# A transformer layer with eleven places in its order of work changed: ten reordered waits, and transfers held until x has landed

**Profile.** One profiled execution on the slowest core, in us unless ns is written; L12 is line 12 of the kernel. 1 busy time (PEld: TensorE's weight loads), 2 busy tenths in 40 slices (PEclk: granted clock), 3 DMA queues, 4 the chain that ended last, 5 costly groups with the idle time before them and its releaser, 6 DMA issues.

```text
span 251.5 us, 5347 instructions; the slowest of 8 cores (249.8 to 251.5 us)
## 1 busy us (share of the span) xinstructions
PE 241.7 (96%) x1934; PEld 234.1 (93%) x1934; DVE 176.2 (70%) x393; ACT 149.0 (59%) x395; POOL 139.7 (56%) x150
## 2 busy tenths in 40 slices
PE   7799999999999999999999999998999999999995
PEld 7699979999999999999999989898999899999984
DVE  1667697778778688888977795799656775333374
ACT  2276898888887668668585593745455323333331
POOL 2345589888894626435344329786857834333320
PEclk9999999999999999999999999999999999999999
DMA  5999234255360000220200000231200001000001
GB/s 119 311 300 343 100 121 131 89 167 167 93 218 30 0 1 3 83 86 1 83 3 0 4 0 3 85 104 66 83 3 0 0 3 43 3 0 4 1 0 42
DMA packets 5786, 18.17 MB, mean 72 GB/s; under 512 B 896, under 2 KB 1408, under 8 KB 5632
## 3 DMA queue, kind: packets, MB, share of 16 engines
q1 hardware_dynamic: 5616, 17.84, 22.1%
q10 hardware_dynamic: 144, 0.00, 0.0%
HBM read 17.31 MB, written 0.52 MB: 71 GB/s over the span
## 4 chain that ended last, share of the span: by engine, by line
PE 64%; DVE 12%; POOL 11%; issue 8%; DMA 2%; ACT 2%; SPq 0%; POOLq 0%; DVEq 0%; ACTq 0%
PE ps_o L138 4%; PE ps_s L138 4%; PE ps_s L140 4%; PE ps_o L140 4%; PE ps_q L138 4%; PE ps_s L139 4%; PE ps_o L139 4%; PE ps_v L138 4%; POOL late_lo L1427 4%; PE ps_q L140 4%; PE ps_q L139 4%; PE ps_v L139 3%; PE ps_v L140 3%; PE ps_k L138 3%; PE ps_k L140 3%
## 5 line engine op out<-in xcount | busy, mean ns | idle before, releaser
L1436 POOL TENSOR_TENSOR wsum_lo<-wsum,wsum_hi 128x256 fp32r<-128x256 f32 (+1 forms) x24 | 22.3, 930 | 38.2 <-ACT wsum_hi L897 38.2
L1114 DVE TENSOR_REDUCE negmax<-ps_s 128x2 f32<-128x512 f32 x32 | 21.9, 688 | 15.6 <-PE ps_s L140 15.4
L1427 POOL TENSOR_TENSOR qk_lo<-raw_chunk,qk_hi 128x512 fp32r<-128x512 f32 x16 | 20.8, 1300 | 10.5 <-ACT qk_hi L857 10.5
L897 ACT CAST wsum_hi<-wsum 128x256 fp32r<-128x256 f32 (+1 forms) x24 | 11.5, 480 | 23.6 <-DVE wsum L1129 23.5
L1459 POOL TENSOR_TENSOR first_weighted<-glu,weightT 128x256 f32<-128x256 f32 x14 | 10.7, 768 | 25.9 <-DVE glu L1242 25.9
L880 ACT ACTIVATE probs<-ps_s,negmax 128x256 f32<-128x256 f32 x48 | 22.6, 476 | 3.3 <-DVE negmax L1114 3.3
L1427 POOL TENSOR_TENSOR vo_lo<-raw_chunk,vo_hi 128x512 fp32r<-128x512 f32 x16 | 20.8, 1301 | 4.4 <-ACT vo_hi L857 4.4
L1427 POOL TENSOR_TENSOR late_lo<-raw_chunk,late_hi 128x512 fp32r<-128x512 f32 x14 | 19.7, 1419 | 2.2 <-DVE chosen_by_rank L1207 2.2
L946 ACT CAST v_hi<-second_weighted 128x256 fp32r<-128x256 f32 x14 | 5.7, 409 | 23.7 <-POOL second_weighted L1459 22.7
L138 PE MATMUL ps_o<-values_hi,vo_hi 128*128 128x256 f32 x64 | 18.4, 288 | 0.3 <-POOL values_lo L1440 0.3
L138 PE MATMUL ps_s<-pair_hi 128*128 128x256 f32 x64 | 18.5, 288 | 0.0
(11 more groups left out here) (304 smaller groups left out, 1012.3 us busy)
## 6 DMA issues: line engine op xcount, KB each, us to landing
raw_chunk<-heads SPq DMA_DIRECT2D x15, 512.0 KB, 6.0
raw_chunk<-ffn SPq DMA_DIRECT2D x12, 512.0 KB, 3.9
mod_rest_sb<-mod_rest SPq DMA_DIRECT2D x1, 1024.0 KB, 11.8
x_sb<-x_tok SPq DMA_DIRECT2D x2, 256.0 KB, 4.4
mod_first_sb<-mod_first SPq DMA_DIRECT2D x1, 512.0 KB, 7.2
raw_chunk<-heads SPq DMA_DIRECT2D x2, 256.0 KB, 8.2
x2T<-x_chan SPq DMA_DIRECT2D x1, 512.0 KB, 12.6
yT<-y_out SPq DMA_DIRECT2D x4, 128.0 KB, 1.9
```

The source lines that it names most:

```text
L897: nc.scalar.copy(wsum_hi[:, columns(i)], flat[:, columns(i)]).then_inc(wsum_hi_ready, 1)
L1114: nc.vector.tensor_reduce(negmax[:, j * QT:(j + 1) * QT], ps_s[j][:].rearrange("p (q s) -> p q s", q=QT), AX.X, ALU.max, negate=True).then ...
L1427: nc.gpsimd.tensor_tensor(lo, source, hi.bitcast(F32), ALU.subtract).then_inc(w_lo_ready, 1)
L1436: nc.gpsimd.tensor_tensor(wsum_lo[:, columns(i)], flat[:, columns(i)], wsum_hi[:, columns(i)].bitcast(F32), ALU.subtract).then_inc(wsum_lo ...
```

**Starting point.**

| | us |
|---|---|
| median of 3 runs | 253.49 (252.95 to 253.7) |
| the profiled execution's own time | 253.27 |
| its span, on the slowest core | 251.5 |
| TensorE (PE) busy | 241.7 (96%) |
| VectorE (DVE) busy | 176.2 (70%) |
| ScalarE (ACT) busy | 149.0 (59%) |
| GpSimd (POOL) busy | 139.7 (56%) |

**Computes.**

```python
mod = (silu(c) @ wmod)                       # 6 rows per batch element: sa, ca, ga, sb, cb, gb
ga, gb = sign(.) * maximum(abs(.), 0.25)
h = layernorm(x) * (1 + ca) + sa
x = x + ga * attention(h, w_qkv, w_o)        # 16 heads of 128, S = 256, D = 256
h = layernorm(x) * (1 + cb) + sb
# ffn: FF = 896, 8 experts of rank 32, the two best of each token
for k in range(2):
    x1 = h @ W1.T + B1[e] (A1[e] h)
    x3 = h @ W3.T + B3[e] (A3[e] h)
    x2 = silu(x1) * x3
    out += (x2 @ W2.T + B2[e] (A2[e] x2)) * rw[:, k]
x = x + gb * out
```

**Patch.** One wait is added in SyncE's list: after the q/k half of head 0's chunk it waits until the second half of x has landed, and only then issues head 0's v/o half and everything behind it. The others move work within the engines' lists. ScalarE loads the Exp table ahead of its first use and the Silu table right behind the Tanh; the first split of step 0 goes behind its exponentials; the split of h2 goes ahead of the exponentials of step +7; the mask copies and the splits of the low-rank inputs interleave with the attention's values; the first late weight chunks are split under the first tile of the feed-forward part, not before it. The spreading of the first choice goes from VectorE to GpSimd, with a semaphore of its own. VectorE takes the first maximum ahead of other work, some low parts and the statistics in other places, and finishes the last tile's product ahead of its low parts. TensorE takes the first low-rank product one step later, and one down-projection product moves from the end of element 0 into the start of element 1. The diff without most of its unchanged lines:

```diff
 AFTER_STEPS = [LATE_CHUNKS[n] for n in range(1, LATE)]
-AFTER_IN_TILE = {2: AFTER_STEPS[1:3], 3: AFTER_STEPS[3:4], 4: AFTER_STEPS[4:5], 5: AFTER_STEPS[5:6], 6: AFTER_STEPS[6:]}
+AFTER_IN_TILE = {2: [], 3: AFTER_STEPS[3:4], 4: AFTER_STEPS[4:5], 5: AFTER_STEPS[5:6], 6: AFTER_STEPS[6:]}
 VECTOR_CHUNKS, POOL_AFTER_H_LO = AFTER_STEPS[1:2], AFTER_STEPS[2:3]
...
-ROUTE = 14
+ROUTE = 13
...
         h2_ready, h2_hi_ready, h2_lo_ready = sem("h2_ready"), sem("h2_hi_ready"), sem("h2_lo_ready")
+        first_spread = sem("first_choice_spread")
         logits_ready, route, gap_ready, tanh_ready = sem("logits_ready"), sem("route"), sem("gap_ready"), sem("tanh_ready")
...
                     sp.dma_start(raw[0][:, 0:QK], heads[0, :, 0:QK]).then_inc(first_qk_loaded, 16)
+                    sp.wait_ge(x_loaded[1], 16)
                     sp.dma_start(raw[0][:, QK:CHUNK], heads[0, :, QK:CHUNK]).then_inc(raw_loaded[0], 16)
...
+                pe.wait_ge(first_spread, q + 1)
                 pe.wait_ge(route, ROUTE * (q + 1))
...
                 if i == LAST_STEP_OF[0] + 8:
+                    lora_a(0, 0)
                     lora_a(0, 1)
...
                     turn_residual(0)
-                if i == LAST_STEP_OF[0] + 7:
-                    lora_a(0, 0)
             turn_masks(0)
...
                     up_first(b, 0)
+                    down_wide(b - 1, FT - 2)
                     down_low(b - 1, FT - 1)
...
                 if after:
-                    down(b, 5)
+                    down_low(b, 5)
             for f in range(FT - 3, FT):
...
-            def copy_masks(q):
+            def copy_masks(q, choices=(0, 1)):
                 act.wait_ge(mask_ready, q + 1)
-                for k in range(2):
+                for k in choices:
                     nc.scalar.copy(masks[q][:, k].rearrange("p e s -> p (e s)"), ps_mask[:, k * ET * S:(k + 1) * ET * S]).then_inc(maskT_ready, 1)
...
             modulate(0, xnT, h32_ready)
+
+            act.wait_ge(consts_ready, 1)
+            nc.scalar.activation(table_probe[:], minus_half[:, 0:QT], ACT.Exp).then_inc(probe_ready, 1)
             split_pair_hi(0, 0)
...
                     split_pair_hi(n, batches(n)[0])
-                if i < FULL:
+                if 0 < i < FULL:
                     for piece in todo[:1]:
...
                     split_values_hi(i - 2)
+                if i == LAST_STEP_OF[0] + 7:
+                    split_h2_hi(0)
                 first, *others = batches(i)
...
                     split_pair_hi(n, batches(n)[0])
+                if i == 0:
+                    split_hi(todo[0])
                 for j in others:
...
                     modulate2(0)
-                if i == LAST_STEP_OF[0] + 6:
-                    split_h2_hi(0)
                 if i == LAST_STEP_OF[0] + 8:
                     tanh_of_gap(0)
+
+                    act.wait_ge(tanh_ready, 1)
+                    nc.scalar.activation(table_probe[:], tanh_gap[:], ACT.Silu).then_inc(probe_ready, 1)
                 late = todo[1:] if i < FULL else todo
...
                     split_hi(piece)
+            copy_masks(0, [0])
             split_values_hi(NSTEPS - 2)
-            copy_masks(0)
+            copy_masks(0, [1])
             copy_column_sums(NSTEPS - 1)
-            split_a_hi(0, [0, 1])
+            split_a_hi(0, [0])
             split_values_hi(NSTEPS - 1)
-
-            act.wait_ge(tanh_ready, 1)
-            nc.scalar.activation(table_probe[:], tanh_gap[:], ACT.Silu).then_inc(probe_ready, 1)
+            split_a_hi(0, [1])
             copy_weights(0)
             split_a_hi(0, [2, 3])
-            for piece in ffn_pieces(AFTER_STEPS[:1]):
-                split_hi(piece)
+            early = ffn_pieces(AFTER_STEPS[:3])
             for b in range(NB):
...
                     split_a2_hi(b - 1)
+                else:
+                    split_hi(early[0])
                 silu_of(b, 1, 0)
...
                 silu_of(b, 0, 1)
+                if b == 0:
+                    for piece in early[1:]:
+                        split_hi(piece)
                 for f in range(2, FT):
...
                             split_hi(piece)
+                if not after:
+                    silu_of(b, FT - 1, 1)
                 split_v_hi(b, FT - 2, 1)
...
                 split_v_hi(b, FT - 1, 0)
-                silu_of(b, FT - 1, 1)
+                if after:
+                    silu_of(b, FT - 1, 1)
             finish_tiles(NB - 1)
...
-            def routing(q, ops=range(ROUTE - 2)):
+            def routing(q, ops=range(ROUTE - 1)):
...
                     elif what == 4:
+                        if k == 0:
+                            at_least(dve, first_spread, q)
                         nc.vector.tensor_tensor(onehot[k][:], ranked[k][:], over_experts(best[k]), ALU.is_equal).then_inc(route, 1)
...
-            def spread_choices(q):
+            def spread_second_choice(q):
                 dve.wait_ge(route, ROUTE * q + 12)
-                at_least(dve, weight_ready, q)
-                for k in range(2):
-                    nc.vector.tensor_copy(chosen[:, :, k, :].rearrange("p t (e r) -> p t e r", e=EXPERTS),
-                                          onehot[k][:].unsqueeze(3).broadcast_to([P, QT, EXPERTS, RANK])).then_inc(route, 1)
+                at_least(dve, mask_ready, q)
+                nc.vector.tensor_copy(chosen[:, :, 1, :].rearrange("p t (e r) -> p t e r", e=EXPERTS),
+                                      onehot[1][:].unsqueeze(3).broadcast_to([P, QT, EXPERTS, RANK])).then_inc(route, 1)
...
                     weigh_values(i - 2)
-                for j in batches(i):
+                if since == 4:
+                    statistics2(0)
+                maximum(i, batches(i)[0])
+                if i in (2, FULL + 1):
+                    split_values_lo(i - 2)
+                for j in batches(i)[1:]:
                     maximum(i, j)
...
                     split_pair_lo(n, batches(n)[0])
-                if 2 <= i < POOL_VALUES + 2:
+                if 2 <= i < POOL_VALUES + 2 and i not in (2, FULL + 1):
                     split_values_lo(i - 2)
...
                 if since == 8:
-                    spread_choices(0)
+                    spread_second_choice(0)
                 for j in others or [first]:
...
                     copy_modulation()
-                if i == FULL:
+                if i == FULL + 2:
                     gates()
-                if since == 3:
-                    statistics2(0)
                 if since == 6:
...
             mask_a(0, 1)
+            step_of_masks(0)
             weigh_values(NSTEPS - 1)
...
             split_first_a_lo(0, 1)
-            step_of_masks(0)
             mask_a(0, 2)
...
                 glu_of(b, 0, 1)
+                if after:
+                    statistics2(q)
                 split_v_lo(b, 0, 0)
...
                 if after:
-                    statistics2(q)
                     normalise2(q)
...
                     split_v_lo(b, f - 2, 2)
+                    if after and f == 2:
+                        split_weights_lo(VECTOR_PIECES[0])
                     if after and f >= 5:
...
                     if after and f == 2:
-                        for piece in VECTOR_PIECES:
-                            split_weights_lo(piece)
+                        split_weights_lo(VECTOR_PIECES[1])
                     if after and f == 3:
                         routing(q, range(3, 12))
-                        spread_choices(q)
+                        spread_second_choice(q)
                     if after and f == 4:
                         step_of_masks(q)
+                if not after:
+                    glu_of(b, FT - 1, 1)
                 split_v_lo(b, FT - 2, 1)
                 split_v_lo(b, FT - 2, 2)
+                if not after:
+                    weigh_last(b, FT - 1)
                 split_v_lo(b, FT - 1, 0)
-                glu_of(b, FT - 1, 1)
-            weigh_last(NB - 1, FT - 1)
+                if after:
+                    glu_of(b, FT - 1, 1)
             finish_tiles(NB - 1)
...
                                         ALU.subtract).then_inc(values_lo_ready, 1)
+
+            def spread_first_choice(q):
+
+                pool.wait_ge(route, ROUTE * q + 6)
+                at_least(pool, mask_ready, q)
+                nc.gpsimd.tensor_copy(chosen[:, :, 0, :].rearrange("p t (e r) -> p t e r", e=EXPERTS),
+                                      onehot[0][:].unsqueeze(3).broadcast_to([P, QT, EXPERTS, RANK])).then_inc(first_spread, 1)
...
                     split_values_lo(i - 2)
+                if i == LAST_STEP_OF[0] + 4:
+                    inverse_deviation2(0)
                 if i == LAST_STEP_OF[0] + 7:
                     split_h2_lo(0)
+                    spread_first_choice(0)
                 if i >= FULL:
                     split_wsum_lo(i)
-                if i == LAST_STEP_OF[0] + 3:
-                    inverse_deviation2(0)
-
```

(7 more changed lines are left out.)

**Predicted.** The prediction took TensorE to bound the kernel, so only its gaps could be won: start minus 1.0, middle minus 1.8, tail minus 0.3, new gaps plus 0.2, in sum minus 2.9 us, giving 250.6 us (range 249.0 to 252.5).

**Outcome.** The kernel now needs 1.0% less time.

| | before | after |
|---|---|---|
| median, us | 253.59 (8 runs) | 250.9 (8 runs) |
| ratio to before | | 0.990, interval 0.9884 to 0.9916 |
| profiled execution, its own time | 253.27 | 250.88 |
| span of its slowest core | 251.5 | 249.1 |

(The text ahead of the prediction has 253.49 us for the kernel before; it was timed again beside the changed one.) The changed kernel is faster by 1.0%.

A forecast was written before the change was run, and what follows sets the result against it.

The forecast's parts named there:

- TensorE bounds the kernel, so only its own gaps can be won: Whole kernel: a change in order can win only TensorE's start before it has work, short middle waits and tail.
- The wait for x lets it land 1.0 us earlier: Start: with 2.75 MB held back, the second half of x lands 1.0 us earlier and the chain passes it on.
- The early Exp table saves nothing: Start: no gain, since the load ends at 19.51 us and the first exponential's maximum is there only at 19.60 us.
- The middle gives 1.8 us: Waits for values_lo and chosen_by_rank, 0.7 us each, and part of 1.22 us idle: 1.8 of 2.6 us won.
- The tail gives 0.3 us: Tail: the 0.6 us v_lo wait shrinks as the last product's VectorE chain starts earlier, minus 0.3 us.
- New gaps cost 0.2 us: The moved low-rank product and router steps should open new TensorE gaps, plus 0.2 us.
- The way to the other side: Held modulation weights delay first heads 3 us; late lora product costs 1 us: 254.6 us; slower by over 0.3%: chance 0.07.

**Why the prediction was right, and which of its steps were not.**

The prediction was 250.6 us in a range of 249.0 to 252.5 us; 250.9 us was measured, a ratio of 0.990. That TensorE's own gaps bound the gain was right. That the sum came so close was luck: 1.0 us of gain at the start did not come, and the middle and the tail gave 0.6 and 0.1 us more than their terms and the added gaps cost 0.2 us less in all.

Rows without another core's number are of core 3, whose start was the same in both kernels (second half of x read at 6.57 and 6.58 us).

**The main cause.** The gain comes from the feed-forward tiles of batch element 0, under which element 1 is routed. There TensorE waited for chains of small steps that stood behind weight splits and a low part in VectorE's and ScalarE's lists. With only the weight splits and the second layer norm's statistics moved in these lists, the stretch from TensorE's turning of element 1's residual to its last mask fell from 19.3 to 17.6 us, and the kernel took 251.6 us beside 253.95 (ratio 0.9903, 0.9869 to 0.9937). With only the first choice's spreading moved to GpSimd it fell to 19.2 us. VectorE's timeline before (start us, duration, engine, line, instruction, idle before) shows what stood in the way:

```profile
154.60 1.52 DVE L1248 TENSOR_TENSOR v_lo<-first_weighted,v_hi 128x256 fp32r<-128x256 f32 x1
156.04 0.75 DVE L1157 BATCH_NORM_STATS2 ln_stats<-ps_s 128x6 f32<-128x256 f32 x2
...
162.34 2.67 DVE L1236 TENSOR_TENSOR late_lo<-raw_chunk,late_hi 128x512 fp32r<-128x512 f32 x2 [1.00 <-ACT late_hi L857]
164.94 1.49 DVE L1248 TENSOR_TENSOR v_lo<-second_weighted,v_hi 128x256 fp32r<-128x256 f32 x1
166.35 1.52 DVE L1248 TENSOR_TENSOR v_lo<-both_weighted,v_hi 128x256 fp32r<-128x256 f32 x1
167.79 0.41 DVE L1242 TENSOR_TENSOR glu<-ps_c,silu 128x256 f32<-128x256 f32 x1
168.12 0.16 DVE L1180 COPY logits<-ps_s 128x16 f32<-128x16 f32 x1
```

and the same work after:

```profile
154.70 0.76 DVE L1174 BATCH_NORM_STATS2 ln_stats<-ps_s 128x6 f32<-128x256 f32 x2
...
159.46 0.68 DVE L1254 TENSOR_TENSOR late_lo<-raw_chunk,late_hi 128x512 fp32r<-128x512 f32 x1
...
161.51 1.22 DVE L1254 TENSOR_TENSOR late_lo<-raw_chunk,late_hi 128x512 fp32r<-128x512 f32 x1
162.66 0.96 DVE L1266 TENSOR_TENSOR v_lo<-second_weighted,v_hi 128x256 fp32r<-128x256 f32 x1
163.81 1.23 DVE L1266 TENSOR_TENSOR v_lo<-both_weighted,v_hi 128x256 fp32r<-128x256 f32 x1 [0.19 <-ACT v_hi L949]
164.96 0.41 DVE L1260 TENSOR_TENSOR glu<-ps_c,silu 128x256 f32<-128x256 f32 x1
165.29 0.16 DVE L1197 COPY logits<-ps_s 128x16 f32<-128x16 f32 x1
```

Before, the second layer norm's statistics stood behind a low part of 1.52 us; after, they stand ahead of it, 1.3 us earlier, and TensorE's wait for the normalised xn is gone. Then, before, VectorE idled 1.0 us for the high part and then did two splits and two low parts in a row, 5.5 us of work, before it could read the router's logits, which TensorE had finished at about 165.7 us. After, ScalarE had made the high parts by 156.7 us, the two splits lay between other work, the first of them before 160.2 us, and the logits were read 2.8 us earlier. Part of this is that the same two splits and two low parts took less time: 5.7 us in all before, 4.1 us after (the last section says beside what). The chain of small routing steps behind them ended in the masks, and TensorE began to turn them at 171.55 us in place of 173.27:

```profile
159.30 0.66 PE L593 MATMUL ps_s<-ident,xn 128*128 128x128 f32 x4 [0.43 <-DVE xn L1167]
...
173.27 0.62 PE L613 MATMUL ps_s<-ident_bf,chosen_by_rank 128*128 128x128 bf16 x8 [0.71 <-DVE chosen_by_rank L1207]
```

```profile
158.78 0.60 PE L595 MATMUL ps_s<-ident,xn 128*128 128x128 f32 x4
...
171.55 0.61 PE L616 MATMUL ps_s<-ident_bf,chosen_by_rank 128*128 128x128 bf16 x8
```

(the first block is TensorE before, the second after). The waits named in these rows are 1.14 us of the 1.8. Such a wait is counted from the end of the matmul before, and matmuls in a row start 0.12 us apart though each is listed as 0.28 us long, so a pause costs 0.16 us more than its row says. From start to start TensorE lost 0.6 us at xn and 0.8 us at the masks, and 0.2 to 0.3 us ahead of the up-projection at 169.45 us, a pause too short for a wait in the listing. That makes 1.7 us.

**"TensorE bounds the kernel, so only its own gaps can be won": right.** The stretches that changed are those in which TensorE stood still before. From 165 to 198 us its idle time fell from 1.22 us to none.

**"The wait for x lets it land 1.0 us earlier": wrong, and the largest miss.** On core 3 the second half of x was read at 6.57 us before and 6.58 us after. Over all cores that time was 4.9 to 6.6 us before and 4.9 to 6.9 after, and over all the profiles it landed at a median of 4.9 us both on the 16 cores with the wait and on the 48 without it. With the wait alone the kernel took 254.2 us beside 253.7, ratio 1.0014 (1.0001 to 1.0028); with everything but the wait it took 251.3 us, ratio 0.9893 (0.9876 to 0.9909). The step that failed is that transfers issued later in the same queue slow the earlier ones. The rate shows that it was not others' share that x lacked: from 4.5 to 5.5 us, while the second half was out, the core's transfers ran at 35 GB/s before and 80 after, against 261 and 273 GB/s in the 1.5 us that follow (last number of each row):

```profile
4.50:5.50 1.00, 1.00 (x9) 1.00 (x9) 0.88 (x5) 0.14 (x1) 0.00 (x0) 1.00 0.35 35
```

```profile
4.50:5.50 1.00, 1.00 (x7) 1.00 (x6) 0.73 (x5) 0.00 (x0) 0.08 (x1) 1.00 0.31 80
```

What makes this hole was not tried. The 1 MB of modulation weights shows what holding back cost them (times of issue, then us to landing), first before, then after:

```profile
L437 SPq DMA_DIRECT2D mod_rest_sb<-mod_rest x1: 1460/1460/1460, 3.5 to 3.5; - x1
...
DMA to landing us min/median/max: 11.8/11.8/11.8
```

```profile
L439 SPq DMA_DIRECT2D mod_rest_sb<-mod_rest x1: 429/429/429, 7.4 to 7.4; - x1
DMA to landing us min/median/max: 8.2/8.2/8.2
```

They were issued 3.9 us later and landed at 15.6 us in place of 15.3. That is what a line gives, which is as long whether it forms early or late; transfers that share one full rate could give it too, so this row alone does not decide between the two. The Trainium skill's page "DMA: Bandwidth & Descriptors", section "Queues, rings and completion order", says that each DMA engine takes the descriptors of a ring in order; by that rule an engine takes up its part of x before what stands behind it, and the traces agree in that x came no earlier without followers. What makes the second half of x late on some cores (up to 7.3 us) was not tried. Nor would an early x always have been passed on: on core 6 of the changed kernel it was read at 5.14 us and the first modulation still came at 10.98 us, since TensorE waited 0.81 us for that modulation's weights.

**"The early Exp table saves nothing": right on core 3, not on every core.** The load moved from 18.23 to 14.11 us and the first exponential starts at 19.64 us in both, since it waits for the maximum. But on a core whose chunk of head weights came late, the cast that waited for it and the table load behind it held the first exponential back: on core 7 before it started at 20.21 us, 2.1 us after its maximum, and from the first to the second copy of the modulation the core took 1.7 us more than the others. In the two kernels that have the table load early and this cast behind the exponentials, the first exponential came with its maximum on all 16 cores. That helps the slowest core only now and then, and no run has these two moves alone.

**"The middle gives 1.8 us": right in kind, short in size, and part of it placed wrongly.** The term took 1.8 of 2.6 us: the waits for values_lo, the low parts of the attention's values (0.7 us), for the choices of experts (0.7 us), and the idle time of 1.22 us between 165 and 198 us. The wait for the choices, at 173.27 us, lies in that idle time and was counted twice, so 1.9 us were there to win by these rows, and 0.7 of them, in the attention, were not won. What came instead was more than the rows had: the wait for xn at 159.30 us, which they left out, and the 0.16 us that each pause costs beyond its row. From the turning of the residual to the first output the kernel gained 2.4 us (1.8 to the masks, 0.6 behind them). The 0.6 us belong to the wide down-projection product that no longer stands on the v_lo it waited for; before:

```profile
196.84 0.38 PE L138 MATMUL ps_v<-v_hi,late_hi 128*128 128x256 f32 x1 [0.45 <-DVE v_lo L1248]
```

With the weight splits and statistics alone this wait stayed, as it did with the spreading alone; with the wide product moved as well it was gone. The attention gave nothing. TensorE's column sums there, and GpSimd's split that they need, before and after:

```profile
65.08 0.40 PE L544 MATMUL ps_c<-wsum_hi,ones_r 128*128 128x512 f32 x1
71.30 0.47 PE L544 MATMUL ps_c<-wsum_hi,ones_r 128*128 128x512 f32 x1
...
69.89 1.31 POOL L1436 TENSOR_TENSOR wsum_lo<-wsum,wsum_hi 128x512 fp32r<-128x512 f32 x1
```

```profile
64.63 0.40 PE L546 MATMUL ps_c<-wsum_hi,ones_r 128*128 128x512 f32 x1
71.28 0.47 PE L546 MATMUL ps_c<-wsum_hi,ones_r 128*128 128x512 f32 x1 [0.21 <-issue]
...
69.89 1.28 POOL L1463 TENSOR_TENSOR wsum_lo<-wsum,wsum_hi 128x512 fp32r<-128x512 f32 x1
```

At 64.63 us TensorE was 0.45 us ahead, the worth of a values_lo wait of 0.40 us at 35.4 us that was gone. One step later the lead was nothing, since GpSimd's split comes at 69.89 us in both: GpSimd ran through its list at its own pace, and TensorE had only arrived earlier at it. Further on TensorE had waits that were not there before:

```profile
89.47 0.35 PE L138 MATMUL ps_o<-values_hi,vo_hi 128*128 128x256 f32 x1 [0.36 <-DVE values_lo L1157]
93.74 0.35 PE L138 MATMUL ps_o<-values_hi,vo_hi 128*128 128x256 f32 x1 [0.28 <-DVE values_lo L1157]
```

in place of one of 0.33 us at 84.29 us, and TensorE fell 0.5 us behind. It made 0.4 us good at the end of the attention (from the last column sum to the turning of the residual 9.5 us before, 9.15 after). From the first modulation to that turning it is 142.9 us in both, and 142.6 us in the kernel that has the moves under the tiles and the spreading on GpSimd but no other move in the attention. VectorE's splits of values_lo are among what was moved, but that the opened waits are the price of one particular move was not isolated.

**"The tail gives 0.3 us": right, somewhat small.** With the last tile's moves alone the time from the first to the last output fell from 40.3 to 39.8 us, 0.4 us by the unrounded times, and the wait of 0.56 us for v_lo was gone.

**"New gaps cost 0.2 us": right that some would open, not where or how large.** They were expected from the moved low-rank product and the router's steps; there none opened. The ones that opened, 0.36 and 0.28 us, wait for values_lo in the attention, and they ate what the moves had won there.

**The way to the other side** (the modulation weights land too late, 254.6 us) did not come: they landed at 15.6 us, and TensorE first used them at 17.1 us on that core. Nor did the low-rank product, one step later, leave a pause. The gains are 1.8 us up to the masks, 0.6 us up to the first output and 0.4 us behind it, 2.8 us in all; the medians differ by 2.7 us.

**What to carry to other kernels.**

When one engine bounds a kernel with short gaps, look at what the releaser's list did before it: here a 1.8 us gain came from placing two weight splits earlier, into other work, and the statistics ahead of a low part, so that a chain of small steps began sooner. A wait that is closed counts only if no other engine runs at its own pace behind it: compare the times of the same event further on, since a lead of 0.45 us can be gone one step later. Holding later transfers back did nothing for earlier ones in the same queue; before counting on that, look whether the queue runs at its full rate while the early transfer is out. And look at all the cores: a cast that waits for a transfer, ahead of urgent work in an engine's list, costs nothing on most cores and 2 us on a core whose transfer is late.

**What was unexpected of the hardware.**

The same instruction on VectorE took very different times, and the long ones lay beside GpSimd's work. The split of 128 x 512 float32 took 0.68 us at 159.46 us, when GpSimd stood idle (from 158.9 to 160.55 us), and 1.22 us at 161.51 us; before, two of them took 2.67 us beside

```profile
162.72 1.75 POOL L1431 TENSOR_TENSOR h_lo<-h,h_hi 128x512 fp32r<-128x512 f32 x1
164.43 3.15 POOL L1427 TENSOR_TENSOR late_lo<-raw_chunk,late_hi 128x512 fp32r<-128x512 f32 x2
```

and a low part of 128 x 256, 0.41 us elsewhere, took 1.49 and 1.52 us there. GpSimd was slowed as well: its h_lo took 1.75 us, a split of the same size 1.28 us elsewhere. The Trainium skill's page "SBUF — State Buffer", section "SBUF: two separate sides", says that a VectorE instruction with two SBUF inputs and a GpSimd instruction that reads SBUF take the same pair of ports, each for its whole length, one after the other. The traces agree with that in kind; no run here took GpSimd's work away to measure it alone. If it holds, the place of a split in VectorE's list is worth more than its own 0.68 us.
